# Softmax of a local attention: exponential head by head from the score bank, with the negated row maximum as bias

## What was changed

VectorE writes the maxima negated and no longer subtracts. ScalarE reads the scores from their bank, four instructions of 128x128, one for each head, each with that head's column of negated maxima as bias, and writes the exponentials to `probs`. The bias is added after the scale, so the factor 8 of the scores moves into the rotary table of Q, which is made once a layer. The semaphore `s_sub` falls away; what waited for it, to write a score bank again, waits for `s_exp`.

```diff
+QK_SCALE = (8.0, 1.0)
...
@@ TensorE, period
-                        pe.wait_ge(s_sub, primed(g * 2))
+                        pe.wait_ge(s_exp, primed(g * 2))
...
@@ TensorE, m_step
-                    pe.wait_ge(s_sub, primed(gt * (UNITS * 2 // 4) + UNITS * 2 - 1))
+                    pe.wait_ge(s_exp, primed(gt * (UNITS * 2 // 4) + UNITS * 2 - 1))
...
@@ ScalarE, period
-                        act.wait_ge(s_sub, primed(g * 2 + e + 1))
-                        nc.scalar.activation(probs[:, e, :], probs[:, e, :], ACT.Exp, scale=8.0).then_inc(s_exp, 1)
+                        act.wait_ge(s_max, primed(g * 2 + e + 1))
+                        act.wait_ge(t_mm, primed(g * 2))
+                        for i in range(GROUP):
+                            cols = slice(i * P, (i + 1) * P)
+                            ins = nc.scalar.activation(probs[:, e, cols], bank[2 + e][:, cols], ACT.Exp, bias=smax[:, e, i:i + 1])
+                        ins.then_inc(s_exp, 1)
...
@@ VectorE, make_tables
-                    nc.vector.tensor_tensor(rope_q[:, a, 0, :], rope_t[:, 2 * a, :], qk_scale[:, a, :], ALU.mult)
+                    nc.vector.scalar_tensor_tensor(out=rope_q[:, a, 0, :], in0=rope_t[:, 2 * a, :], scalar=QK_SCALE[a],
+                                                   in1=qk_scale[:, a, :], op0=ALU.mult, op1=ALU.mult)
...
@@ VectorE, period
-                        nc.vector.tensor_reduce(smax[:, e, :], s3, AX_X, ALU.max).then_inc(s_max, 1)
-                        dve.wait_ge(s_max, primed(g * 2 + e + 1))
-                        dve.wait_ge(t_mm, primed(g * 2))
-                        nc.vector.tensor_tensor(probs[:, e, :].rearrange("p (h t) -> p h t", h=GROUP), s3,
-                                                smax[:, e, :, None].to_broadcast([P, GROUP, SEQ]), ALU.subtract).then_inc(s_sub, 1)
+                        nc.vector.tensor_reduce(smax[:, e, :], s3, AX_X, ALU.max, negate=True).then_inc(s_max, 1)
```

More of the change, by code:

```diff
@@ L205, in build @@
         b_mm, b_copied = sem("qk_transposed"), sem("qkT_copied")
-        s_mm, s_max, s_sub, s_exp = sem("scores_done"), sem("max_ready"), sem("scores_minus_max"), sem("probs_ready")
+        s_mm, s_max, s_exp = sem("scores_done"), sem("negated_max_ready"), sem("probs_ready")
         t_mm, t_copied = sem("probs_transposed"), sem("probsT_copied")
@@ L938, in _ @@
             for s in (centred, f_added, fin_ok, h_lo, h_ok, link1, link2, mask_made, norm1_ok,
-                      norm2_ok, norm_sum, norms, o_lo, o_norm, r_sum, rotated, s_max, s_sub, var1, var2, var_ok,
+                      norm2_ok, norm_sum, norms, o_lo, o_norm, r_sum, rotated, s_max, var1, var2, var_ok,
                       x1_made, x1_sum, x_added, xmax_ok, xn_hi, xn_lo, xn_ok, xo_norm, xs_hi,
@@ L1058, in make_tables @@
                 for a in range(2):
-                    nc.vector.tensor_tensor(rope_q[:, a, 0, :], rope_t[:, 2 * a, :], qk_scale[:, a, :], ALU.mult)
+                    nc.vector.scalar_tensor_tensor(out=rope_q[:, a, 0, :], in0=rope_t[:, 2 * a, :], scalar=QK_SCALE[a],
+                                                   in1=qk_scale[:, a, :], op0=ALU.mult, op1=ALU.mult)
                     for lo, hi in ((0, HALF), (HALF, 0)):
-                        ins = nc.vector.tensor_tensor(rope_q[:, a, 1, lo:lo + HALF], rope_t[:, 2 * a + 1, lo:lo + HALF],
-                                                      qk_scale[:, a, hi:hi + HALF], ALU.mult)
+                        ins = nc.vector.scalar_tensor_tensor(out=rope_q[:, a, 1, lo:lo + HALF], in0=rope_t[:, 2 * a + 1, lo:lo + HALF],
+                                                             scalar=QK_SCALE[a], in1=qk_scale[:, a, hi:hi + HALF],
+                                                             op0=ALU.mult, op1=ALU.mult)
                 ins.then_inc(tables, 1)
```

## The program it belongs to

```python
q = l2norm(q) * qs
k = l2norm(k) * ksc
...
q = q * cos * scale + rotate_half(q) * sin * scale
k = k * cos * inv + rotate_half(k) * sin * inv
...
sim = jnp.einsum('bhwie,bhwje->bhwij', bq, bk2) * QK_SCALE      # QK_SCALE = 8.0
sim = jnp.where(mask, -jnp.finfo(sim.dtype).max, sim)
attn = jax.nn.softmax(sim, -1)
out = jnp.einsum('bhwij,bhwje->bhwie', attn, bv2)
```

## Baseline

| | before |
|---|---|
| time, median of 3 | 3628.51 us (3625.45 to 3632.04) |
| span of the profiled execution | 3621.4 us |
| TensorE matmul busy | 3462.4 us (96%) |
| VectorE busy | 2565.4 us (71%) |
| ScalarE busy | 1545.6 us (43%) |
| GpSimd busy | 1561.7 us (43%) |
| chain that ended last | TensorE 75%, VectorE 17%, issue 5%, ScalarE 2%, GpSimd 1% |

### Its profile

The page is one execution under the profiler, slowest core; times in us unless marked ns, Lnnn a source line. Parts: engine busy times, 40 slices in busy tenths (PEclk is TensorE's granted clock), DMA queues, the critical chain, the costliest instruction groups (busy, mean ns, idle before and its releaser), DMA issues.

```text
span 3621.4 us, 64786 instructions
## 1 busy us (share of the span) xinstructions
PE 3462.4 (96%) x21404; PEld 2926.8 (81%) x21404; DVE 2565.4 (71%) x5217; ACT 1545.6 (43%) x2756; POOL 1561.7 (43%) x1213
## 2 busy tenths in 40 slices
PE   6999899999999999999999999999999999999998
PEld 5888688887788887788887888887888877888876
DVE  3554887765887756878756877856877856877755
ACT  3433444444444434444444444434444434444443
POOL 0000666630666630666620766611666612666610
PEclk8887899999999999999999999999999999999998
DMA  2000100001000001000001000000000001000001
GB/s 66 30 24 28 37 1 0 0 14 35 24 0 0 0 14 42 17 0 0 0 21 36 17 0 0 0 25 32 17 0 0 0 25 32 16 0 0 0 31 64
DMA packets 63187, 58.74 MB, mean 16 GB/s; under 512 B 29892, under 2 KB 54592, under 8 KB 63040
## 3 DMA queue, kind: packets, MB, share of 16 engines
q1 hardware_dynamic: 63040, 56.88, 5.3%
HBM read 52.67 MB, written 4.19 MB: 16 GB/s over the span
## 4 chain that ended last, share of the span: by engine, by line
PE 75%; DVE 17%; issue 5%; ACT 2%; POOL 1%; DVEq 0%; DMA 0%; POOLq 0%; SPq 0%; ACTq 0%
PE bank L320 14%; PE bank L322 13%; PE bank L321 13%; PE bank L616 9%; PE bank L666 5%; DVE work L1044 4%; PE bank L650 3%; DVE work L1046 3%; DVE work L1049 3%; PE bank L659 3%; PE bank L642 3%; DVE work L1053 2%; PE bank L517 2%; PE bank L611 2%; PE bank L559 2%
## 5 line engine op out<-in xcount | busy, mean ns | idle before, releaser
L1232 POOL TENSOR_TENSOR work<-work 128x512 f32<-128x512 f32 x384 | 487.8, 1270 | 987.6 <-DVE work L1046 985.2
L1236 POOL TENSOR_TENSOR work<-work,half 128x8 f32<-128x8 f32 x384 | 644.1, 1677 | 29.2
L320 PE MATMUL bank<-wqkv,xs 128*128 128x512 f32 x1156 | 507.3, 439 | 16.5 <-DVE work L1046 11.5
L322 PE MATMUL bank<-wqkv,xs 128*128 128x512 f32 x1156 | 458.7, 397 | 0.0
L616 PEld LDWEIGHTS bank<-work 64*128 64x128 f32 x3072 | 370.1, 187 | 109.4 <-issue 109.4
L321 PE MATMUL bank<-wqkv,xs 128*128 128x512 f32 x1156 | 456.3, 395 | 0.0
L616 PE MATMUL bank<-work 64*128 64x128 f32 x3072 | 443.7, 285 | 0.0
L1240 POOL TENSOR_TENSOR work<-work 128x512 f32<-128x512 f32 x384 | 400.6, 1043 | 30.1
L666 PEld LDWEIGHTS bank<-work 128*128 128x128 f32 x3072 | 394.1, 194 | 23.5 <-issue 7.4
L666 PE MATMUL bank<-work 128*128 128x65 f32 x3072 | 393.4, 272 | 5.2 <-ACT work L861 5.2
L1044 DVE TENSOR_TENSOR work<-bank,rope_q 128x256 f32<-128x256 f32 x772 | 289.5, 416 | 130.5 <-ACT work L837 110.4
(11 more groups left out here) (135 smaller groups left out, 6974.5 us busy)
## 6 DMA issues: line engine op xcount, KB each, us to landing
work<-in_L_ffn_Wqkv_dram SPq DMA_DIRECT2D x42, 512.0 KB, 3.6
work<-in_L_ffn_W_dram SPq DMA_DIRECT2D x24, 341.0 KB, 3.2
work<-in_L_ffn_Wo_dram SPq DMA_DIRECT2D x14, 512.0 KB, 3.4
work<-in_x_dram SPq DMA_DIRECT2D x32, 128.0 KB, 2.1
work<-in_L_ffn_W_dram SPq DMA_DIRECT2D x6, 512.0 KB
work<-in_ctx_dram SPq DMA_DIRECT2D x16, 128.0 KB, 2.1
x_after_xattn<-work SPq DMA_DIRECT2D x16, 128.0 KB, 1.9
work<-x_after_xattn SPq DMA_DIRECT2D x8, 256.0 KB, 2.8
```

The lines of the kernel that those rows point to most:

```text
L320: pe.matmul(out_ap, lhs(0), rhs(0), start=first, stop=False)
L322: return pe.matmul(out_ap, lhs(1), rhs(0), start=False, stop=last)
L1232: nc.gpsimd.tensor_tensor(qkr[:, n, :], m1[:, n, :], m2[:, n, :], ALU.add).then_inc(rope_sum, 1)
L1236: nc.gpsimd.tensor_tensor(rnorm[:, n, :], norm2[:, n, :], half[:, 0:HPC], ALU.pow).then_inc(rnorms, 1)
```

## Expected

The prediction took TensorE's almost gapless queue in the attention stage as the bound. From 3628.5 us it added 29 us of delay and took off 4 us at layer edges: 3653 us, 8 times in 10 between 3622 and 3672.

## On the chip

The kernel now needs 1.2% more time.

| | before | after |
|---|---|---|
| time, median | 3627.82 us (3625.45 to 3632.04, 4 runs) | 3670.02 us (3666.51 to 3672.46, 4 runs) |
| ratio to before | | 1.0116, 95% interval 1.0102 to 1.013 |
| span of the profiled execution | 3621.4 us | 3664.7 us |
| TensorE matmul busy | 3462.4 us | 3505.5 us |
| VectorE busy | 2565.4 us | 2401.6 us |

The kernel became 42 us slower. VectorE was relieved of 265.5 us of subtractions, yet its busy time fell by 164 us only; the groups of instructions of the kernel after say where the rest went (busy us, mean ns of one | idle before, releaser). They answer to the earlier trace rows.

What follows compares the result with a forecast made beforehand.

Steps and rivals of the forecast that it cites:

- The size of ScalarE's step: Attention stage: four 128x128 exponentials with bias take 1.14 us against 0.63, so 0.51 us more twice a unit, about 196 us.
- So the hole of 0.6 us stays, and the 265 us are taken out of slack: TensorE's wait before the head-output transpose in every second unit remains; VectorE's 265.5 us of removed subtractions gain nothing there.
- The delay of TensorE in a unit: Second exponential, 0.51 us longer ahead of two copies; probability copy had 0.21 us to spare, so values product comes 0.30 us late.
- The swallowing: In the 96 units with batch preparation, the 0.6 us hole before the head-output transpose absorbs the 0.30 us delay.
- The term that was missing: For the other 96 units the prediction counted only the unswallowed delay, 96 x 0.30 = 29 us.
- At the edges of the six layers [...] the chain gets some 0.3 us shorter: At layer edges, where the softmax chain is exposed, it shortens by some 0.3 us; 4 us taken off in all.
- The sum: Whole kernel: 3628.5 + 29 - 4 = 3653 us.
- The strongest counter-case: Rotation of Q starts earlier in units with the hole; 52.1 us of waiting goes, about 3577 us; chance of over 0.2% faster 0.14.

## Review

### Why the prediction was right in its direction and mechanism, and 17 us short

The prediction gave 3653 us, 3622 to 3672; measured were 3670 us. The main cause of the slowdown is that ScalarE's four exponentials of 128x128 take 1.14 us where the one of 128x512 took 0.63 us, and that the second set stands in ScalarE's queue ahead of two copies that TensorE is about to need. With that set moved behind the two copies and nothing else changed, the kernel takes 3609.6 us instead of 3670; with a single exponential it takes 3613.6 us; with the four exponentials alone put into the kernel before, 3690.8 us.

The attention stage of a layer runs through 32 units of one batch and eight heads each. In every second one the kernel before had a hole of 0.6 us in TensorE's queue, 52.1 us in all, in front of the transpose of the head outputs, which waits for VectorE's normalisation. Point by point:

- The size of ScalarE's step. It was taken from four instructions of 128x128 with a bias in the cross-attention stage, 1.14 us, and it measured 1.14 us. By the Trainium skill, ScalarE: Activation LUTs, What ACT_TABLE_LOAD costs, an instruction with a pointer as bias takes 280 ns + 0.833 ns an element and neighbours overlap by 93 ns; worked out from that page, an estimate of 1.27 us for four. The order of size agrees, the trace's 1.14 us decides.
- "So the hole of 0.6 us stays, and the 265 us are taken out of slack": VectorE's relief was priced at nothing in the repeated units. Right: in the changed kernel with one exponential for all four heads, so without ScalarE's burden, 84 holes of 0.6 us are there and every repeated unit has its old length.
- The delay of TensorE in a unit. It was set at 0.30 us (0.51 us of longer step less the 0.21 us by which ScalarE's copy of the probabilities had been early), and it measured 0.25 to 0.27 us. The copy ahead of it in ScalarE's queue, of the transposed queries and keys, also came too late, by 0.20 us, which the prediction did not follow; the values product stands right behind it.
- The swallowing. That a hole of 0.6 us absorbs the delay of the units ahead of it held: the interval with the hole is 0.25 us shorter in its first part and 0.26 us longer in the rest, so that these units kept their lengths (11.67 and 17.47 us before, 11.68 and 17.48 after). The delay is left over in 15 units of each layer, 90 in all: 90 times 0.26 are 23 us against the 29 forecast (96 times 0.30).
- The term that was missing. For the units without a hole the prediction said that "nothing" swallows the delay and counted the delay as all that happens there. But a later product also makes VectorE's chain later, and no row was followed from there to GpSimd. One unit in four ends with VectorE's clamp of the squared norms, an instruction of 128x8 that had started 0.11 us ahead of a GpSimd add of 128x512; now it starts 0.14 us behind it and takes 1.15 us instead of 0.17. The normalisation behind it is late, and a new hole opens in eight units of each layer, which lengthens them by 0.40 us: 0.40 x 48 = 19 us (a ninth, in the last unit but one, belongs to the edges). With the clamp written as a reduction, which took 0.17 us each of its 386 times, every hole closed, and the changed kernel fell from 3670 to 3608 us and the kernel before from 3626 to 3564; the two stayed 44 us apart, since nothing then swallows any of the delay.
- "At the edges of the six layers [...] the chain gets some 0.3 us shorter", 4 us in all. About 7 us came back there, but not in this way. TensorE's wait for the softmax chain in the last unit but one of a layer did fall, from 1.83 to 1.45 us. But a new hole of 0.34 us opened in the same unit, and in the one layer that can be compared at full clock the unit took 10.40 us before and 10.45 after. What came back is clock: in five of six layers of the kernel before TensorE's granted clock fell behind that wait and the unit took 12.0 us; after, it took 10.45 us in all six, which makes about 8 us. No step of the prediction had this, so that the term came out near its size is luck. What the shorter chain gives where neither hole nor clock interferes shows in the two kernels with the clamp as a reduction: 10.27 against 10.03 us at full clock, 0.24 us a layer.
- The sum, by the measured unit lengths: about 23 us of delay not swallowed, 19 us of new holes, 7 us back at the edges, together 35; measured from the first scores of each layer to those of its last unit are 36 us. The last 6 us lie ahead of the first layer, between the layers and behind the last one, and were not taken apart.
- The strongest counter-case, in which VectorE's freed time pulls its chain forward and the 52 us go, did not occur, for the reason given: the rotation of Q, with which VectorE's long chain begins, waits for ScalarE's square, and VectorE's idle time ahead of it only grew, from 130.5 to 293.6 us in all.

Of the clamp, the Trainium skill says, SBUF — State Buffer, SBUF: two separate sides, that VectorE and GpSimd share one pair of ports, that "the shared pair is an exclusive lock, not a bandwidth split", and that whichever of a GpSimd operation and a VectorE operation in a two-port mode starts first keeps it for the whole instruction. The trace agrees as far as it can show: where the clamp starts behind GpSimd's add it ends within 0.04 us of it, and the reduction of the same eight results never waits. In which mode the clamp runs no trace here shows.

### What to carry to other kernels

Moving work from a slack engine's instruction into another engine's is priced by what stands behind that instruction in the second engine's queue: here 0.51 us of extra ScalarE work, twice a unit, made the kernel 42 us slower with the second set in front of two copies, and cost the repeated units nothing with that set behind them. When a delay is passed on to a second engine, follow it there until its chain ends, above all past short instructions that run close to the start of another engine's long one. A hole in the bottleneck's queue hides a delay only until somebody closes it.

### What the runs showed of the hardware

- A VectorE tensor_scalar of 128x8 took 0.17 us when it started ahead of GpSimd's 128x512 add and up to 1.18 us in the repeated units when the add had started before it; its mean went from 631 to 874 ns without any change to it. A reduction of 128x16 to 128x8 took 0.17 us in all 386 cases. The waiting does not vanish: with the reduction, the first cast of the batch preparation behind it (128x128) went from a mean of 214 ns to 618 ns over its 97 cases. In this kernel it came where time was to spare.
- TensorE's granted clock fell in the kernel before, behind a stretch in which it had waited 1.83 us; not behind the wait of 1.45 us in the same place of the kernel after. Windows of the kernel before, then after (us, busy times by engine, PEclk, DMA share, GB/s):

```profile
2382.00:2385.00 3.00, 1.17 (x10) 0.80 (x9) 1.06 (x2) 1.59 (x3) 0.47 (x1) 1.00 0.00 0
2385.00:2389.00 4.00, 4.00 (x18) 3.51 (x19) 0.60 (x2) 1.07 (x2) 0.00 (x0) 0.60 0.00 0
```

```profile
2412.00:2415.00 3.00, 1.55 (x12) 1.11 (x12) 0.63 (x1) 2.38 (x8) 0.20 (x1) 1.00 0.00 0
2415.00:2418.00 3.00, 3.00 (x22) 2.74 (x22) 0.61 (x2) 1.07 (x2) 0.00 (x0) 1.00 0.00 0
```

  The mean of 0.60 is near the lower of the two levels, 1.2 of 2.4 GHz. The wait alone does not decide it. The first layer of the kernel before had the wait of 1.83 us and no fall. In the changed kernel with the clamp as a reduction the wait was 1.45 us in all six layers, and the clock fell in three of them; two layers of that kernel, 3.5 us from 0.6 us behind the restart:

```profile
1313.13:1316.63 3.50, 3.50 (x18) 3.39 (x17) 0.61 (x2) 0.63 (x2) 0.00 (x0) 0.59 0.00 0
1845.30:1848.80 3.50, 3.50 (x27) 3.25 (x27) 0.61 (x2) 1.61 (x4) 0.00 (x0) 1.00 0.00 0
```

  Behind waits of 1.05 us (one exponential for all heads) and 0.28 us (exponentials behind the copies) it never fell. A fall made the unit 1.5 to 1.6 us longer; what else decides it was not tested.
- Four exponentials of 128x128 with a bias column took 1.14 us out of PSUM and 1.28 us out of SBUF (these with a scale of 8 as well; the two were not tested apart); one of 128x512 took 0.69 us with a bias out of PSUM and 0.63 us without one out of SBUF.
